# Statistics' scales a step later, split normalisations and router weights, and stages dealt anew, in a two-layer transformer kernel

### Which function is being tuned?

```python
def _layernorm(x, axis=-1, eps=1e-05):
    m = jnp.mean(x, axis=axis, keepdims=True)
    v = jnp.var(x, axis=axis, keepdims=True)
    return (x - m) / jnp.sqrt(v + eps)
...
    def _L1_attn_ref(x, W, b):
...
        params = jnp.einsum('btc,dc->btd', x, W) + b
        gates, values = jnp.split(params, 2, axis=-1)
        gates = jax.nn.sigmoid(gates)
        values = jnp.tanh(values)
        _, hidden = jax.lax.associative_scan(_scan_op, (gates, values), axis=1)
        return hidden
...
    def _L1_ffn_ref(x, rms_weight, router_w, w_gate, w_up, w_down, sw_gate, sw_up, sw_down):
...
        h = _rmsnorm(x, rms_weight)
        ht = h.reshape(-1, d)
        logits = ht @ router_w
        probs = jax.nn.softmax(logits, axis=-1)
        topv, topi = jax.lax.top_k(probs, K)
        topv = topv / jnp.sum(topv, axis=-1, keepdims=True)
        w_dense = jnp.zeros((t, e), ht.dtype).at[jnp.arange(t)[:, None], topi].set(topv)
        g = jnp.einsum('td,edf->tef', ht, w_gate)
        u = jnp.einsum('td,edf->tef', ht, w_up)
        eo = jnp.einsum('tef,efd->ted', jax.nn.silu(g) * u, w_down)
        moe = jnp.einsum('te,ted->td', w_dense, eo)
        sh = jax.nn.silu(ht @ sw_gate) * (ht @ sw_up) @ sw_down
        return (moe + sh).reshape(b, s, d)
    x = L0_attn_x
    x = _layernorm(x + _L0_attn_ref(x, L0_attn_Wq, L0_attn_Wk, L0_attn_Wv), axis=-1)
    x = _layernorm(x + _L0_ffn_ref(x, L0_ffn_router_w, L0_ffn_router_b, L0_ffn_expert_w, L0_ffn_expert_b), axis=-1)
    x = _layernorm(x + _L1_attn_ref(x, L1_attn_W, L1_attn_b), axis=-1)
    x = _layernorm(x + _L1_ffn_ref(x, L1_ffn_rms_weight, L1_ffn_router_w, L1_ffn_w_gate, L1_ffn_w_up, L1_ffn_w_down, L1_ffn_sw_gate, L1_ffn_sw_up, L1_ffn_sw_down), axis=-1)
```

### What does the change do?

The scales on GpSimd become stages of their own (SCALE0_OF, SCALE1_OF, SCALE2_OF), so that they can stand in a later step than the statistics on VectorE; so do the sigmoids (SIG0, SIG1). The four normalisations of XNORM are split into XNORM0 and XNORM1, two tiles each, and the router's weights are split after the top-8 search (ROUTE1 and ROUTE2), with a semaphore between. The last twelve matmuls of layer 0's expert product are four stages instead of one. The lists of the opening and of the steps are dealt anew: LIN1 of quarter 2 and STAT0 of quarter 3 stand in the opening, HID of quarter 1 goes to its end.

```diff
--- before.py
+++ after.py
@@ -1003,6 +1003,7 @@
         gu_ps, sil_ok, act_ok, dn_ps, dn_add = sem("gu_ps"), sem("sil_ok"), sem("act_ok"), sem("dn_ps"), sem("dn_add")
         dve_c, act_c = sem("dve_c2"), sem("act_c2")
         stored = sem("stored")
+        topped = sem("topped")
         x2_low, w1_low = sem("x2_low"), sem("w1_low")
         mul_ok, hi_ok, lo_ok = sem("mul_ok"), sem("hi_ok"), sem("lo_ok")
         whi_ok, wlo_ok, hlo_ok, r1_ok = sem("whi_ok"), sem("wlo_ok"), sem("hlo_ok"), sem("r1_ok")
@@ -1019,27 +1020,34 @@
 
 
 
-        (ADD, STAT0, NORM, TURN, LIN0, LIN1, Y0_LAST, SCAN0, SCAN1, HID, STAT1, SCALE1, TURN1, ROUTE0, ROUTE1, SHARE, XNORM,
-         DONE, STAT2, NORM2) = range(20)
+        (ADD, STAT0, SCALE0_OF, NORM, TURN, LIN0, LIN1, SIG0, SIG1, Y0_LAST, SCAN0, SCAN1, HID, STAT1, SCALE1_OF,
+         SCALE1, TURN1, ROUTE0, ROUTE1, ROUTE2, SHARE, XNORM0, XNORM1, DONE, STAT2, SCALE2_OF, NORM2) = range(27)
 
         opening = {
-            "pe": ((Y0_LAST, 3), (TURN, 0), (LIN0, 0), (TURN, 1), (LIN1, 0), (HID, 0), (LIN0, 1), (LIN1, 1), (TURN1, 0),
-                   (TURN, 2), (HID, 1), (ROUTE0, 0), (LIN0, 2)),
-            "dve": ((ADD, 0), (STAT0, 0), (ADD, 1), (NORM, 0), (STAT0, 1), (TURN, 0), (ADD, 2), (NORM, 1), (ADD, 3),
-                    (TURN, 1), (SCAN0, 0), (SCAN1, 0), (HID, 0), (STAT1, 0), (STAT0, 2), (SCALE1, 0), (NORM, 2),
-                    (SCAN0, 1), (TURN1, 0), (SCAN1, 1), (TURN, 2), (HID, 1), (ROUTE0, 0), (ROUTE1, 0)),
-            "act": ((NORM, 0), (TURN, 0), (NORM, 1), (LIN0, 0), (TURN, 1), (LIN1, 0), (LIN0, 1), (LIN1, 1), (SCALE1, 0),
-                    (NORM, 2), (TURN1, 0), (TURN, 2), (ROUTE0, 0), (LIN0, 2)),
-            "pool": ((STAT0, 0), (STAT0, 1), (LIN0, 0), (LIN1, 0), (LIN0, 1), (STAT1, 0), (LIN1, 1), (STAT0, 2), (LIN0, 2)),
+            "pe": ((Y0_LAST, 0), (Y0_LAST, 1), (TURN, 0), (Y0_LAST, 2), (LIN0, 0), (TURN, 1), (LIN1, 0),
+                    (Y0_LAST, 3), (LIN0, 1), (HID, 0), (LIN1, 1), (TURN, 2), (LIN0, 2), (TURN1, 0), (LIN1, 2),
+                    (ROUTE0, 0), (HID, 1),),
+            "dve": ((ADD, 0), (STAT0, 0), (ADD, 1), (NORM, 0), (STAT0, 1), (TURN, 0), (ADD, 2), (NORM, 1),
+                    (STAT0, 2), (TURN, 1), (SCAN0, 0), (NORM, 2), (SCAN1, 0), (ADD, 3), (HID, 0), (STAT1, 0),
+                    (TURN, 2), (SCALE1, 0), (SCAN0, 1), (TURN1, 0), (SCAN1, 1), (STAT0, 3), (ROUTE0, 0), (ROUTE1, 0),
+                    (ROUTE2, 0), (HID, 1),),
+            "act": ((NORM, 0), (TURN, 0), (NORM, 1), (LIN0, 0), (TURN, 1), (LIN1, 0), (NORM, 2), (LIN0, 1),
+                    (TURN, 2), (LIN1, 1), (SCALE1, 0), (LIN0, 2), (TURN1, 0), (LIN1, 2), (ROUTE0, 0),),
+            "pool": ((SCALE0_OF, 0), (SCALE0_OF, 1), (SIG0, 0), (SCALE0_OF, 2), (SIG1, 0), (SIG0, 1), (SCALE1_OF, 0),
+                    (SIG1, 1), (SIG0, 2), (SIG1, 2), (SCALE0_OF, 3),),
         }
-        beside = {0: ((SHARE, 0), (LIN1, 2), (STAT1, 1)), 1: ((SCALE1, 1), (XNORM, 0)), 2: ((TURN1, 1),),
-                  3: ((ROUTE0, 1), (SCAN0, 2)), 4: ((ROUTE1, 1),), 5: ((SHARE, 1), (SCAN1, 2), (XNORM, 1)), 6: ((HID, 2),),
-                  7: ((STAT1, 2),), 8: ((STAT0, 3),), 9: ((DONE, 0),), 10: ((STAT2, 0),),
-                  11: ((SCALE1, 2), (NORM, 3), (NORM2, 0)), 12: ((TURN1, 2), (XNORM, 2)), 13: ((ROUTE0, 2), (TURN, 3)),
-                  14: ((ROUTE1, 2), (LIN0, 3)), 15: ((SHARE, 2), (LIN1, 3)), 16: ((SCAN0, 3),), 17: ((SCAN1, 3),),
-                  18: ((DONE, 1),), 19: ((STAT2, 1),), 20: ((HID, 3), (NORM2, 1)), 21: ((STAT1, 3),), 22: ((SCALE1, 3),),
-                  23: ((TURN1, 3), (XNORM, 3)), 24: ((ROUTE0, 3),), 25: ((ROUTE1, 3),), 26: ((SHARE, 3),),
-                  27: ((DONE, 2),), 28: ((STAT2, 2),), 29: ((NORM2, 2),), 36: ((DONE, 3), (STAT2, 3), (NORM2, 3))}
+        beside = {0: ((SHARE, 0), (STAT1, 1)), 1: ((SCALE1_OF, 1), (XNORM0, 0), (NORM, 3)),
+                  2: ((SCALE1, 1), (SCAN1, 2), (TURN1, 1), (SCAN0, 2)), 3: ((XNORM1, 0),), 4: ((ROUTE0, 1),),
+                  5: ((HID, 2), (ROUTE1, 1), (XNORM0, 1)), 6: ((ROUTE2, 1), (XNORM1, 1)),
+                  7: ((SHARE, 1), (STAT1, 2)), 8: ((SCALE1_OF, 2), (TURN, 3)),
+                  9: ((SCALE1, 2), (DONE, 0), (LIN0, 3), (SIG0, 3)), 10: ((XNORM0, 2), (TURN1, 2), (STAT2, 0)),
+                  11: ((LIN1, 3), (SIG1, 3), (SCALE2_OF, 0)), 12: ((ROUTE0, 2), (SCAN0, 3)),
+                  13: ((ROUTE1, 2), (NORM2, 0)), 14: ((ROUTE2, 2), (XNORM1, 2)), 15: ((SHARE, 2), (SCAN1, 3)),
+                  16: ((HID, 3),), 17: ((STAT1, 3),), 18: ((DONE, 1), (SCALE1_OF, 3)), 19: ((STAT2, 1),),
+                  20: ((SCALE2_OF, 1), (SCALE1, 3)), 21: ((NORM2, 1), (XNORM0, 3)), 22: ((TURN1, 3),),
+                  23: ((ROUTE0, 3),), 24: ((ROUTE1, 3), (XNORM1, 3)), 25: ((ROUTE2, 3),), 26: ((SHARE, 3),),
+                  27: ((DONE, 2),), 28: ((STAT2, 2),), 29: ((SCALE2_OF, 2),), 30: ((NORM2, 2),),
+                  36: ((DONE, 3), (STAT2, 3), (SCALE2_OF, 3), (NORM2, 3))}
 
         in_order = list(opening["pe"]) + [u for i in sorted(beside) for u in beside[i]]
         tr_uses = [[u for u in in_order if u[0] in (TURN, HID, TURN1, (ROUTE0, SHARE)[i])] for i in range(2)]
@@ -1153,14 +1161,10 @@
                 pool.tensor_scalar(gv, gv, 0.5, 0.5, ALU.mult, ALU.add).then_inc(g_ok, 1)
 
             def stage(g, q):
-                if g == STAT0:
-                    scales(0, q)
-                elif g in (LIN0, LIN1):
-                    sigmoid(q, g - LIN0)
-                elif g == STAT1:
-                    scales(1, q)
-                elif g == STAT2:
-                    scales(2, q)
+                if g in (SCALE0_OF, SCALE1_OF, SCALE2_OF):
+                    scales((SCALE0_OF, SCALE1_OF, SCALE2_OF).index(g), q)
+                elif g in (SIG0, SIG1):
+                    sigmoid(q, (SIG0, SIG1).index(g))
 
             late = slice(QN // 2, QN)
 
@@ -1266,9 +1270,10 @@
                     hT_out(q)
                 elif g == ROUTE0:
                     lg_out(q)
-                elif g == XNORM:
+                elif g in (XNORM0, XNORM1):
                     act.wait_ge(xr_ok, QT * (q + 1))
-                    normalise(act, 1, q, range(QT))
+                    half_of = (XNORM0, XNORM1).index(g)
+                    normalise(act, 1, q, range(2 * half_of, 2 * half_of + 2))
                 elif g == NORM2:
                     normalise(act, 2, q, range(ON_DVE[2], QT))
                 elif g == SHARE:
@@ -1447,8 +1452,11 @@
                                            ALU.mult))
                 dve.wait_ge(dve_c, v)
                 for n in range(QT):
-                    v = tick(dve.max(top[:, n, :], p1[:, n, :]))
-                dve.wait_ge(dve_c, v)
+                    dve.max(top[:, n, :], p1[:, n, :]).then_inc(topped, 1)
+
+            def route_weights(q):
+
+                dve.wait_ge(topped, QT * (q + 1))
                 v = tick(dve.tensor_tensor(red[:, :], top[:, :, 0], top[:, :, 1], ALU.add))
 
                 v = tick(dve.memset(top[:, :, TOP1:], -1.0))
@@ -1500,6 +1508,8 @@
                     route_in(q)
                 elif g == ROUTE1:
                     route_out(q)
+                elif g == ROUTE2:
+                    route_weights(q)
 
 
             early, late = slice(0, QN // 2), slice(QN // 2, QN)
@@ -1650,10 +1660,10 @@
                                          (r1_hi[:, k, :], r1_lo[:, k, :]), k == 0, k == 1)
                 w.then_inc(lg_ps, 1)
 
-            def last_y0():
+            def last_y0(t):
                 pe.wait_ge(y0_add, QT)
-                for k in range(HELD, 3 * NT):
-                    y0_piece(k)
+                for part in range(3):
+                    y0_piece(HELD + 3 * t + part)
 
             def stage(g, q):
                 if g == TURN:
@@ -1661,7 +1671,7 @@
                 elif g in (LIN0, LIN1):
                     linear(q, g - LIN0)
                 elif g == Y0_LAST:
-                    last_y0()
+                    last_y0(q)
                 elif g == HID:
                     hidden_T(q)
                 elif g == TURN1:
```

### Where does the old version spend its time?

The page is one execution under the profiler, slowest core; times in us unless marked ns, Lnnn a source line. Parts: engine busy times, 40 slices in busy tenths (PEclk is TensorE's granted clock), DMA queues, the critical chain, the costliest instruction groups (busy, mean ns, idle before and its releaser), DMA issues.

```text
span 484.9 us, 8447 instructions
## 1 busy us (share of the span) xinstructions
PE 392.3 (81%) x2883; PEld 307.4 (63%) x2883; DVE 332.6 (69%) x1045; ACT 217.9 (45%) x480; POOL 198.8 (41%) x305
## 2 busy tenths in 40 slices
PE   3566789988978967676587899998889988898991
PEld 1344556656756744544366779877778876787881
DVE  1588889999999844488887555666834766457443
ACT  2214557666765657376144144242543433333231
POOL 8700314323232244187223034446523655255552
PEclk9979999999999989588698599899989999989997
DMA  6920000000000000000000011120210203002301
GB/s 190 292 80 2 2 3 4 1 3 4 1 4 2 3 3 0 2 1 1 1 0 0 2 66 60 29 66 22 76 55 24 66 24 109 23 3 87 110 22 43
DMA packets 15274, 18.07 MB, mean 37 GB/s; under 512 B 2560, under 2 KB 10112, under 8 KB 15232
## 3 DMA queue, kind: packets, MB, share of 16 engines
q1 hardware_dynamic: 15232, 17.54, 11.9%
HBM read 15.17 MB, written 2.16 MB: 36 GB/s over the span
## 4 chain that ended last, share of the span: by engine, by line
PE 35%; DVE 12%; POOL 4%; ACT 3%; issue 2%; ACTq 0%; POOLq 0%; DVEq 0%
PE mm L1604 18%; PE dn L1604 9%; PE tr L1604 3%; DVE above L1318 2%; POOL rstd L1141 2%; DVE bst L1372 2%; PE mm L1568 2%; POOL act_lo L1174 2%; ACT x L1071 1%; DVE uw L1527 1%; DVE half L1511 1%; PE tr L1630 1%; PE tr L1597 1%; ACT half L1289 1%; DVE thr L1329 1%
## 5 line engine op out<-in xcount | busy, mean ns | idle before, releaser
L347 POOL TENSOR_SCALAR_AFFINE_SELECT probs<-probs 128x1024 f32<-128x1024 f32 x32 | 35.3, 1106 | 91.9 <-ACT probs L428 91.9
L542 DVE TENSOR_REDUCE mx<-abank 128x2 f32<-128x512 f32 (+1 forms) x96 | 65.4, 686 | 5.7 <-PE abank L714 3.9
L1174 POOL TENSOR_TENSOR act_lo<-act_in,act_hi 128x256 fp32r<-128x256 f32 x72 | 53.9, 770 | 32.0 <-ACT act_hi L1284 31.6
L428 ACT ACTIVATE probs<-bbank 128x512 f32<-128x512 f32 x96 | 56.6, 609 | 21.5 <-PE bbank L728 21.4
L1511 DVE SCALAR_TENSOR_TENSOR half<-half,mm 128x512 f32<-128x512 f32 x36 | 24.7, 687 | 53.7 <-ACT half L1289 53.4
L1604 PE MATMUL mm<-hT_hi,w_hi 128*128 128x512 f32 x144 | 58.8, 408 | 0.0
L1604 PE MATMUL mm<-hT_hi,w_lo 128*128 128x512 f32 x144 | 58.0, 403 | 0.0
L1604 PE MATMUL mm<-hT_lo,w_hi 128*128 128x512 f32 x144 | 57.8, 401 | 0.0
L1604 PE MATMUL dn<-w_hi,act_hi 128*128 128x256 f32 x144 | 41.7, 289 | 13.4 <-POOL act_lo L1174 13.4
L1180 POOL TENSOR_TENSOR act_in<-half,uw 128x256 f32<-128x256 f32 x32 | 30.1, 940 | 47.7 <-DVE uw L1527 47.7
L1284 ACT CAST act_hi<-act_in 128x256 fp32r<-128x256 f32 x72 | 27.7, 404 | 46.7 <-DVE act_in L1530 36.2
(11 more groups left out here) (243 smaller groups left out, 930.6 us busy)
## 6 DMA issues: line engine op xcount, KB each, us to landing
wb<-shares SPq DMA_DIRECT2D x32, 256.0 KB, 3.3
x<-in_L_attn_x SPq DMA_DIRECT2D x8, 256.0 KB, 5.0
out<-x SPq DMA_DIRECT2D x8, 256.0 KB, 2.6
w<-in_L_ffn_w_down SPq DMA_DIRECT2D x1, 1024.0 KB, 10.2
w_nat<-in_L_attn_W SPq DMA_DIRECT2D x1, 512.0 KB, 6.2
e0w<-in_L_ffn_expert_w SPq DMA_DIRECT2D x1, 256.0 KB, 5.4
qT<-nmT SPq DMA_DIRECT2D x16, 12.0 KB
e0b<-in_L_ffn_expert_b SPq DMA_DIRECT2D x1, 128.0 KB, 6.1
```

What stands on the lines that cost most here:

```text
L347: pool.affine_select(out=part, in_=part, compare_op=ALU.is_ge, fill=0.0, base=0, pattern=[[0, 8], [1, P]], channel_multiplier=-1).then_inc ...
L428: act.activation(probs[:, u, k % 6, :], bbank[n % 3][:, :], ACT.Exp, scale=SCALE).then_inc(b_exp, 1)
L542: dve.tensor_reduce(mx[:, t, par, pairs[0]:pairs[-1] + 1], abank[n % 2][:, :].rearrange("p (h s) -> p h s", h=len(pairs)), AX.X, ALU.max). ...
L1174: pool.tensor_tensor(act_lo[:, j % 2, at].bitcast(F32R), act_in[:, j % 2, at], act_hi[:, j % 2, at], ALU.subtract).then_inc(lo_ok, 1)
```

### What were the times without the change?

| | |
|---|---|
| time, median of 3 | 484.69 us (484.37 to 488.41) |
| profiled execution, its own time | 486.58 us |
| its span in the trace | 484.9 us |
| granted TensorE clock, mean | 0.923 |
| TensorE (PE) busy | 392.3 us, 81% |
| TensorE weight loads (PEld) | 307.4 us, 63% |
| VectorE (DVE) busy | 332.6 us, 69% |
| ScalarE (ACT) busy | 217.9 us, 45% |
| GpSimd (POOL) busy | 198.8 us, 41% |

### What did the forecast say?

The prediction took TensorE's waits in the expert steps, and its idle time and half clock in the opening, as what could be saved: 484.7 - 9 - 8 = 467.7 us, predicted as 468 us, range 462 to 476.

### Faster or slower?

The edit saved 4.0% of the run time.

With the change the kernel takes 466.89 us (median of 4, 464.83 to 468.90) against 486.55 us before (median of 4, 484.37 to 488.56): a ratio of 0.9597 with a 95% interval of 0.9526 to 0.9667, so about 19.7 us less. The profiled execution took 467.58 us.

A forecast was written before the change was run, and what follows sets the result against it.

The forecast's parts named there:

- The steps, forecast at 9 us: 36 expert steps behind the first down projection: later scales and split normalisations give back about 9 us of TensorE's waits.
- two thirds of the 13.4 us: Expert steps: of TensorE's ten waits for GpSimd's low half, 13.4 us in all, about 9 us go.
- a loss of 1 us from VectorE's load in step 2: Step 2: two scans, a scaling and a low half more on VectorE may give 1 us back, within the 9 us.
- The opening, forecast at 8 us: From 236 us to the first down projection at 290.7 us: fuller clock and less idle time save about 8 us.
- the denser order would keep the full clock: Opening, 268 to 280 us at granted clock 0.50: 12 us there hold what 6 us hold at full clock.
- The wait of 1.5 us inside those 8 us: Opening, after the first gate products: VectorE's hidden addition behind the router's weights costs about 1.5 us, taken into the 8.
- The other side: Opening's cross waits and half clock, plus step 2's VectorE load, eat both gains: 490 us; slower was given 0.03.
- The division of the normalisations: Expert steps: ScalarE's four normalisations, 2.07 us ahead of the high half, split two and two; within the 9 us.

### Why was the prediction right, and where its terms were off?

The prediction was 468 us (462 to 476); the kernel took 466.9 us, against 486.6 us before. It rested on two sums, 8 us for the opening and 9 us for the expert steps, 17 us together; the measured gain is 19.7 us. The mechanism of both was right. The steps' term was too small, and two waits on transfers of router weights, which were not forecast, took part of the gain back.

**The main cause.** GpSimd computes the scales of a layernorm with a power operation, and it stood in the step of VectorE's statistics. GpSimd works in order, so the low half of the activations, which TensorE's down products need, queued behind a power operation that itself waited for the statistics. One step later the statistics are done. With the six scales of the steps put back beside their statistics, and all else as in the change, the kernel took 483.2 us instead of 466.9 us, the down products' wait for the low half rose from 3.7 to 14.1 us, and GpSimd again sat idle for 1.7 us before a power operation of 1.64 us. The delay does not work alone: in the old dealing, with four scales later and nothing else moved but one normalisation, the time fell only from 486.0 to 481.4 us, because a normalisation that needed the scales stood in the same step, and another wait that had been covered came to light.

**The steps, forecast at 9 us.** The step of the prediction was that two thirds of the 13.4 us of waits for the low half go. Of these waits 9.7 us went, so the mechanism was right. But the new steps are worth more: with the opening in its old order and the new steps the kernel took 473.3 us, 12.7 us less than before, and with the new opening and the old steps 479.2 us, 12.3 us more than with both. Two things were left out. The first is the first down product: its wait for the scales of step 0 was 0.48 us before the change, but behind the new opening with the old steps it was 3.18 us, and the new steps take that away too. The second is the clock: in the run with the old opening TensorE was idle for 5.5 us of the steps instead of 13.6 us, and busy for 166.2 us instead of 171.2 us for the same matmuls, at a granted clock of 1.00 instead of 0.97. In the changed kernel itself the busy time fell only to 169.1 us, so this second part differs between the two executions.

**The wait in SyncE's queue, not forecast.** The prediction looked for a loss of 1 us from VectorE's load in step 2; behind that work the trace shows a wait of 0.18 us. The wait came in SyncE's queue. The change moved the normalisation of the output's first quarter from step 11 to step 13, the store of that quarter waits for it, and a transfer of router weights stands behind the store in the same queue; TensorE lost 2.76 us. With the store two transfers later the kernel took 462.3 us instead of 466.9 us and the wait was gone. The diff shows that this normalisation moves, and the question what else waits for it was not asked.

**The opening, forecast at 8 us.** It is worth 6.4 us (473.3 us with its old order and the new steps, against 466.9 us) to 6.8 us (479.2 us with the new opening and the old steps, against 486.0 us). The interval of the second run reaches from 4.7 to 9.2 us, so the 8 us are not refuted. The reasoning held: TensorE's idle time up to the first down product fell from 9.5 to 4.7 us, and its busy time from 45.2 to 39.7 us for the same matmuls, as the granted clock rose from 0.78 to 0.84. Measured to the first down product the gain is 10.3 us, but some 3 us of that belong to the scales that left step 0. The forecast that the denser order would keep the full clock for most of the time from 268 to 280 us came true in part: 0.50 became 0.72, with 0.50 left from 272 to 276 us.

**The wait of 1.5 us inside those 8 us**, after the first gate products, because VectorE does the hidden addition late, did not come: TensorE went without a wait from the first gate products to the second and on to the first down products. A wait that was not priced came just behind, 2.09 us before the second down products. The linear product that left step 0 had covered the time of the first transfer of router weights; without it VectorE stood idle for 1.41 us until the weights had landed, and GpSimd's scales and low half came behind. With the old opening, and the scales in the same place, this wait was 0.36 us. That some 1.7 us of the 2.09 us are the transfer's is read from these two traces and not shown by a run of its own.

**The other side**, cross waits and a half clock that eat both gains, did not come: the largest new wait in the opening was 1.3 us, for a gate on ScalarE, and the linear products ahead of the router ran at a granted clock of 1.00.

**The division of the normalisations** was counted within the 9 us. Undivided, in the places where they hurt before, they brought back two waits of 1.4 us, and the kernel took 470.95 us instead of 466.9 us. How much of the 4.1 us is theirs for good stays open, since the intervals of the two ratios, 0.9650 to 0.9725 and 0.9526 to 0.9667, overlap. The division of the router's weights was not tried alone.

### What carries over to other kernels?

On an in-order engine, ask of every small operation whether its input is ready when its turn comes; a power operation of 1.64 us cost TensorE 2.1 us when it first had to wait 1.7 us for its input, and nothing where that wait was gone and no transfer was late. When a producer moves later, follow every consumer, the stores and the queue that issues them among them: here a store that waited 2 steps longer held up a transfer that had nothing to do with it. When work moves away from between two others, ask what it had covered: here it was a transfer, and 1.4 us of it came to light. And count the gain of removed waits on TensorE with the granted clock: in the run with the old opening and the new steps the steps' matmuls took 166.2 us of busy time where the kernel before took 171.2 us.

### What did the hardware show beyond that?

The granted clock fell in one kernel and stayed in another where both run the same instructions. The kernel with the later store is the changed kernel up to step 12, and its first logits among the steps start 2.6 us earlier. Both chains of waits there, first the changed kernel's, then that of the kernel with the later store (start us, us, what):

```profile
300.34 2.57 PE tr L1614 x24
302.92 2.88 PE mm L1614 x12
```

```profile
297.76 2.58 PE tr L1614 x24
300.34 4.45 PE mm L1614 x12
```

The first rows are 24 matmuls of 8 columns each, the second the same 12 matmuls of 512 columns right behind them: 2.88 us in the one, 4.45 us in the other, with no wait of TensorE between. The windows around the second rows show a granted clock of 1.00 from 302 to 306 us in the changed kernel and 0.66 from 299 to 303 us in the other. The kernel before lost its clock at this place too (0.57 from 304 to 308 us). The Trainium skill, "TensorE: Matmul & The Clock Gate", section "Wait — 56ns, not 53.3ns?", gives start-to-start times of 426.7 ns at the half and 215.7 ns at the full clock for 512 columns; in the changed kernel neighbouring ones start 0.43 us apart at 275.5 us, and twelve of them take 2.75 us, 229 ns each, at the full clock. The trace agrees on the first and is 13 ns longer on the second. One such fall is 1.6 us. Each kernel was traced in a single execution, so a difference of 1 or 2 us between two such traces need not be the effect of an edit.
